# A fused Mamba-2 and RWKV block: dt projected in four column tiles, two dummy activations dropped, shorter skip, a residual add moved, and new orders on every engine

### Which function is being tuned?

```python
xn = layernorm(x)                                  # x: 32 sequences x 256 tokens x 128
# branch s: Mamba-2, on a second layer norm u = layernorm(xn) * gamma + beta
z, xs, Bm, Cm, dt = split(u @ W_in + b_in)         # 256, 256, 64, 64 and 8 (heads)
dt = softplus(dt + dt_bias)
decay = exp(dt * -exp(A_log))
h = decay * h + (dt * xs) outer Bm                 # per token, head, head_dim, state
y = (h . Cm + D_skip * xs) * silu(z)
s = xn + y @ W_out + b_out
# branch g: RWKV channel mix on xn and xn shifted by one token
xr, xk = mu_r * xn + (1 - mu_r) * xn_prev, mu_k * xn + (1 - mu_k) * xn_prev
g = silu(sigmoid(xr @ W_r.T) * (square(relu(xk @ W_k.T)) @ W_v.T))
out = x + s * g
```

### Which lines change?

The diff does five things beside a new order of the pieces on all four engines.

- dt is projected with the weights as the stationary operand, padded to 32 columns and placed in four 32-partition tiles, one for each tile of 128 tokens; ACT adds the bias on the way to SBUF (`dt_lines`), PE transposes it back, and ACT reads it as before. The bias matmul is gone.
- ACT's two dummy activations in each step (`do_warmE`, `do_warmS`) are gone.
- The skip `D_skip * xs`, four ACT operations of 256 columns in each step, becomes two of 512.
- The last addition to the residual (`add_residual` on DVE) becomes `do_final` on POOL.
- The prologue loads the weights in two parts, centres the first group on ACT and runs 20 matmuls on a constant before the inputs come; the last group is gated, projected and stored in two halves.

```diff
-            def project_dt(p, part):
-                if part == 0:
-                    dt_bias()
-                for t in range(2 * part, 2 * part + 2):
-                    last = mm(front[0][:, 32 + t * HEADS:32 + (t + 1) * HEADS], u_t[p][:, t * P:(t + 1) * P],
-                              w_in[:, W_XD + INNER:W_XD + XD], start=False, stop=True, skip_group_check=True)
+            def project_dt(p):
+                for t in range(TILES):
+                    last = mm(front[0][t * LINES:(t + 1) * LINES, 0:P], w_in[:, W_XD + INNER:W_XD + XD], u_t[p][:, t * P:(t + 1) * P],
+                              start=True, stop=True)
+                last.then_inc(dt_lines_ps, 1)
+
+            def transpose_dt(g):
+                pe.wait_ge(dt_lines_ready, g + 1)
+                nc.tensor.transpose(front[0][:, P:2 * P], dt_lines[:, :], eye[:, :]).then_inc(dt_ps, 1)
...
             def skip(p, c):
-                for r in range(2):
-                    last = fn(y_ps[r][:, c * 2 * P:(c + 1) * 2 * P].rearrange("p (q a j) -> p q a j", q=SEQS, a=2),
-                              xs_t[p][:, c, :].rearrange("p (q a r j) -> p q a r j", q=SEQS, a=2, r=2)[:, :, :, r, :],
-                              ACT.Copy, scale=colc[:, C_DSK + c:C_DSK + c + 1])
-                last.then_inc(skip_done, 1)
+                fn(y_all[:, :, c * 2 * P:(c + 1) * 2 * P].rearrange("p r (b j) -> p r b j", j=C),
+                   xs_t[p][:, c, :].rearrange("p (b r j) -> p r b j", r=2, j=C),
+                   ACT.Copy, scale=colc[:, C_DSK + c:C_DSK + c + 1]).then_inc(skip_done, 1)
...
+            def dt_from_lines(g):
+                act.wait_ge(dt_lines_ps, g + 1)
+                fn(dt_lines[:, :], front[0][:, 0:P], ACT.Identity, bias=bias_col[:, 8:9]).then_inc(dt_lines_ready, 1)
...
-            def do_warmE(s, p):
-                fn(table_warm[:, 1:2], neg_a[:, 0:1], ACT.Exp)
-            def do_warmS(s, p):
-                fn(table_warm[:, 0:1], neg_a[:, 0:1], ACT.Silu)
...
+            def do_final(s, p):
+                go = s - 2
+                pool.wait_ge(gated_out_ready, go + 1)
+                pool.wait_ge(residual_ready, go + 1)
+                x_o = x_all[:, bass.ds(go * TILES, TILES), :]
+                tt(x_o, gated_out[:, :].rearrange("p (t d) -> p t d", d=D), x_o, ALU.add).then_inc(final_ready, 1)
...
+            pe.wait_ge(setup_pool, 1)
+            for n in range(20):
+                mm(bcast[n % 2][:, :], share_b[:, :], share_b[:, :].unsqueeze(1).to_broadcast([BIAS_ROWS, TILES, P]), start=True, stop=True)
```

The start of ACT's list for one step, before and after, up to the first activation of the exponential's table (`tanh`):

```diff
-                do_xst0  do_xst1  do_ar  do_dtxr  do_xs0  do_normu0  do_xs1  do_normu1  do_bc  do_krelu
-                do_gate  do_g0  do_skip0  do_normx0  do_warmE  do_normx1  do_ut  do_tanh
+                do_ak  do_xst0  do_ar  do_xst1  do_gate  do_normu0  do_xs0  do_xs1  do_bc  do_normu1
+                do_krelu  do_skip0  do_dtxr  do_kact  do_g0  do_g1  do_normx0  do_ut  do_tanh
```

POOL's list for one step:

```diff
-                do_xc  do_rstd  do_split  do_resid  do_dtx1  do_dtxr  do_dtx0  do_yz2  do_gxn
+                do_xc  do_rstd  do_split  do_dtxr  do_resid  do_gxn  do_yz2  do_final  do_dtx0  do_dtx1
```

More of the change, by code:

```diff
@@ L20 @@
 TOK = TILES * P
-XD = INNER + HEADS
+LINES = 32
+XD = INNER + LINES
 EPS = 1e-5
@@ L138, in build @@
         bcast = [ctx.enter_context(nc.psum_tensor(f"bcast{i}", [P, 512], F32)) for i in range(2)]
-        y_ps = [ctx.enter_context(nc.psum_tensor(f"y_ps{i}", [P, 512], F32)) for i in range(2)]
+        y_all = ctx.enter_context(nc.psum_tensor("y_all", [P, 2, TOK], F32))
         misc = ctx.enter_context(nc.psum_tensor("misc", [P, 512], F32))
@@ L232, in _ @@
                     sp.dma_start(x_all[:, at, :], x_tiles[:, at, :]).then_inc(x_in[i], 16)
-            with sp.Fori(0, GROUPS, 1) as g:
+            with sp.Fori(0, GROUPS - 1, 1) as g:
                 sp.wait_ge(final_ready, g + 1)
@@ L236, in _ @@
                 sp.dma_start(out_tiles[:, at, :], x_all[:, at, :]).then_inc(stored, 16)
-            sp.wait_ge(stored, 16 * GROUPS)
+            for q in range(2):
+                at = (GROUPS - 1) * TILES + 2 * q
+                sp.wait_ge(final_ready, GROUPS + q)
+                sp.dma_start(out_tiles[:, at:at + 2, :], x_all[:, at:at + 2, :]).then_inc(stored, 16)
+            sp.wait_ge(stored, 16 * (GROUPS + 1))
         @block.tensor
@@ L251, in _ @@
                     mm(misc[q * STATE:(q + 1) * STATE, 2 + n:3 + n], wraw[:, at:at + STATE], beta, start=True, stop=True)
-            pe.wait_ge(setup_dve, 1)
-            mm(misc[:, P:P + HEADS], gated_xn[:, 0, :], wraw[:, W_XD + INNER:W_XD + XD], start=True, stop=True).then_inc(setup_pe, 1)
+            for m in range(TILES):
+                last = mm(misc[m * LINES:(m + 1) * LINES, 6:7], wraw[:, W_XD + INNER:W_XD + XD], beta, start=True, stop=True)
+            last.then_inc(setup_pe, 1)
             def spread(b, p, h):
@@ L347, in output, with last_output @@
                     last.then_inc(out_ps, 1)
+            def last_output(q):
+                to = (misc, front[0])[q]
+                mm(to[:, 0:2 * P], share_b[:, :], row_parts[:, :].unsqueeze(1).to_broadcast([BIAS_ROWS, 2, D]),
+                   start=True, stop=True, skip_group_check=True)
+                pe.wait_ge(yz_last_ready, q + 1)
+                for r in range(2):
+                    for c in range(HALVES):
+                        at = W_O + c * D
+                        last = mm(to[:, r * P:(r + 1) * P], yz[:, c, (2 * q + r) * P:(2 * q + r + 1) * P], wraw[:, at:at + D],
+                                  start=False, stop=True, skip_group_check=True)
+                last.then_inc(out_last_ps, 1)
             def output_bias():
-                mm(misc[:, :], share_b[:, :], row_parts[:, HEADS:HEADS + D].unsqueeze(1).to_broadcast([BIAS_ROWS, TILES, D]),
+                mm(misc[:, :], share_b[:, :], row_parts[:, :].unsqueeze(1).to_broadcast([BIAS_ROWS, TILES, D]),
                    start=True, stop=True, skip_group_check=True)
@@ L449, in do_mA1, with do_mB0, do_mB1, do_b1 @@
                 apply_masks(pb, 0, 1)
[L451 to L458, removed]
+            def do_mB0(s, p):
+                g, pb = s, 1 - p
+                pe.wait_ge(setup_dve, 1)
+                pe.wait_ge(masks_ready, g * 2)
+                apply_masks(pb, 1, 0)
+            def do_mB1(s, p):
+                pb = 1 - p
+                apply_masks(pb, 1, 1)
+            def do_b1(s, p):
+                gb, pb = s - 1, 1 - p
+                spread(gb, pb, 1)
+            def do_first(s, p):
+                project_dt(0)
+                transpose_dt(0)
+                pe.wait_ge(late_in, 64)
+                for c in range(HALVES):
+                    mm(y_all[:, c, :], sel[:, 0:P], sel[:, 0:TOK], start=True, stop=True)
             def do_xsT0(s, p):
@@ L498, in do_k, with do_out0 @@
                 mm(front[0][:, :], wraw[:, W_K:W_K + P], xk_t[:, :, :], start=True, stop=True).then_inc(k_ps, 1)
+            def do_out0(s, p):
+                full = False
+                go = s - 2
+                pe.wait_ge(rkv_ready, s if full else min(s, GROUPS))
+                pe.wait_ge(yz_first_ready, go + 1)
+                pe.wait_ge(yz_second_ready, go + 1)
+                output(go, p, 0)
             def do_G(s, p):
                 g = s
-                pe.wait_ge(setup_dve, 2)
+                pe.wait_ge(setup_dve, 1)
                 pe.wait_ge(xs_ready, g * 2 + 2)
@@ L505, in do_G, with do_out1 @@
                 products()
-            def do_b2(s, p):
-                gb, pb = s - 1, 1 - p
-                spread(gb, pb, 2)
+            def do_out1(s, p):
+                go = s - 2
+                output(go, p, 1)
             def do_r0(s, p):
@@ L520, in do_Tu @@
                 transpose_u(g + 1)
[L522 to L528, removed]
-            def do_b3(s, p):
-                gb, pb = s - 1, 1 - p
-                spread(gb, pb, 3)
-            def do_b4(s, p):
-                gb, pb = s - 1, 1 - p
-                spread(gb, pb, 4)
             def do_r1(s, p):
@@ L541, in do_r1, with do_b3, do_p, do_b4 @@
                 last.then_inc(r_ps, 1)
[L543 to L547, removed]
+            def do_b3(s, p):
+                gb, pb = s - 1, 1 - p
+                spread(gb, pb, 3)
+            def do_p(s, p):
+                n, f, b, o = stages(s)
+                gb, go, pb = s - 1, s - 2, 1 - p
+                if o:
+                    pe.wait_ge(gated_out_ready, go + 1)
+                else:
+                    pe.wait_ge(rkv_ready, gb + 1)
+                prefixes(pb)
+            def do_b4(s, p):
+                gb, pb = s - 1, 1 - p
+                spread(gb, pb, 4)
+            def do_dtn(s, p):
                 g = s
@@ L550, in do_dtn0, with do_off0, do_Tx, do_off1 @@
                 pe.wait_ge(ut_ready, g + 2)
-                project_dt(1 - p, 0)
-            def do_dtn1(s, p):
-                project_dt(1 - p, 1)
```

(227 more changed lines are left out.)

1135 lines of the change are left out of this document (494 added, 641 removed).

### What does the profiler show before the change?

How to read it: one execution, slowest core, us unless ns; L and a number is a source line. 1 busy time by engine, 2 the same in 40 slices (tenths; PEclk the granted TensorE clock), 3 DMA queues, 4 the chain that set the end, 5 groups by cost and what they waited for, 6 DMA issues and landing times.

```text
span 372.9 us, 11855 instructions
## 1 busy us (share of the span) xinstructions
PE 320.8 (86%) x4356; PEld 241.9 (65%) x4356; DVE 314.0 (84%) x817; ACT 301.6 (81%) x689; POOL 201.3 (54%) x286
## 2 busy tenths in 40 slices
PE   1989699897989899898989989898989979798673
PEld 1655577666676677767666667767766757667452
DVE  3665679799989979798998989798898979799894
ACT  2689788898989888888989898988989898878310
POOL 5354563836555583745556493745548384354601
PEclk9998879899999989899999999898999999999989
DMA  7561000001010000101010000101010000000001
GB/s 214 147 170 58 2 0 4 1 3 30 3 30 3 30 2 3 31 3 30 3 30 3 29 2 4 31 2 31 2 32 0 4 28 4 28 3 30 4 28 58
DMA packets 17815, 10.40 MB, mean 28 GB/s; under 512 B 736, under 2 KB 17504, under 8 KB 17760
## 3 DMA queue, kind: packets, MB, share of 16 engines
q1 hardware_dynamic: 17760, 9.66, 8.9%
HBM read 5.46 MB, written 4.19 MB: 26 GB/s over the span
## 4 chain that ended last, share of the span: by engine, by line
PE 58%; ACT 19%; issue 11%; POOL 5%; DVE 4%; DMA 1%; SPq 0%; ACTq 0%; POOLq 0%; DVEq 0%
PE front L264 9%; PE y_ps L295 8%; PE front L334 6%; ACT L1015 4%; POOL gated_xn L1422 4%; PE front L278 4%; ACT xn L887 4%; PE bcast L261 4%; PE misc L322 4%; PE front L357 4%; PE front L498 3%; PE front L271 3%; PE misc L458 3%; PE front L311 2%; ACT r_tanh L1029 2%
## 5 line engine op out<-in xcount | busy, mean ns | idle before, releaser
L1534 DVE TENSOR_TENSOR_SCAN bcast<-bcast,starts 128x384 f32<-128x384 f32 x128 | 122.2, 957 | 23.4 <-PE bcast L261 23.3
L1542 DVE TENSOR_TENSOR masks<-bcast,g_all 128x384 f32<-128x384 f32 x128 | 68.6, 546 | 0.6
L1407 POOL TENSOR_TENSOR dtx<-xs,dt 128x256 f32<-128x256 f32 x32 | 19.1, 618 | 74.3 <-DVE dt L1561 69.9
L261 PE MATMUL bcast<-decay_rows,sel 128*128 128x384 bf16 x128 | 41.8, 343 | 4.4 <-DVE masks L1542 4.0
L1338 POOL TENSOR_TENSOR xc<-x_all,mean 128x512 f32<-128x512 f32 x16 | 16.6, 1040 | 50.9 <-ACT xn L887 41.5
L334 PE MATMUL front<-u_t,w_in 128*128 128x256 f32 x128 | 41.0, 454 | 0.0
L295 PEld LDWEIGHTS y_ps<-masks,dtx 64*32 64x32 f32 x2048 | 28.5, 106 | 12.7 <-issue 12.3
L264 PE MATMUL front<-u_t,w_in 128*128 128x512 f32 x64 | 35.9, 650 | 0.0
L295 PE MATMUL y_ps<-masks,dtx 64*32 64x128 f32 (+1 forms) x2048 | 33.9, 248 | 1.3 <-DVE masks L1542 1.0
L344 PE MATMUL misc<-wraw,yz 128*128 128x128 f32 x256 | 34.5, 279 | 0.0
L344 PEld LDWEIGHTS misc<-wraw,yz 128*128 128x128 f32 x256 | 33.3, 196 | 0.6
(11 more groups left out here) (139 smaller groups left out, 872.2 us busy)
## 6 DMA issues: line engine op xcount, KB each, us to landing
x_all<-x SPq DMA_DIRECT2D x16, 256.0 KB, 2.8
out<-x_all SPq DMA_DIRECT2D x16, 256.0 KB, 2.2
wraw<-weights SPq DMA_DIRECT2D x1, 644.0 KB, 4.5
sel<-selectors SPq DMA_DIRECT2D x1, 320.0 KB, 5.1
triangles<-bf_consts SPq DMA_DIRECT2D x1, 128.0 KB, 4.6
rowc<-rows SPq DMA_DIRECT2D x1, 76.0 KB, 4.9
eye<-identity SPq DMA_DIRECT2D x1, 64.0 KB, 4.4
colc<-cols SPq DMA_DIRECT2D x1, 6.5 KB, 2.4
```

Of the source, the lines that this page charges most:

```text
L261: mm(bcast[h % 2][:, 0:WIDE], sel_head[:, h, :], decay_rows[p][:, :], start=True, stop=True).then_inc(bcast_ps, 1)
L1534: v.tensor_tensor_scan(bcast[h % 2][:, 0:WIDE], bcast[h % 2][:, 0:WIDE], starts[:, :, :].rearrange("p q i -> p (q i)"), 0.0, ALU.mult, ALU ...
L1542: v.tensor_tensor(masks[:, h, :].rearrange("p (q i) -> p q i", q=SEQS), bcast[h % 2][:, 0:WIDE].rearrange("p (q i) -> p q i", q=SEQS), g_a ...
```

### How long did it take before?

| what | value |
|---|---|
| time, median of 3 runs | 372.55 us (370.87 to 372.94) |
| the profiled execution's own time | 374.65 us |
| its span in the profile | 372.9 us |
| PE busy | 320.8 us (86%) |
| PEld busy | 241.9 us (65%) |
| DVE busy | 314.0 us (84%) |
| ACT busy | 301.6 us (81%) |
| POOL busy | 201.3 us (54%) |
| mean granted TensorE clock, share of full | 0.957 |
| chain that ended last | PE 58%, ACT 19%, issue 11%, POOL 5%, DVE 4%, DMA 1% |
| DMA share of 16 engines, in the loop (71 to 350 us) | 0.05 |

### Faster or slower?

New time over old: 0.900, so faster.

The changed kernel takes 335.37 us (334.83 to 335.51, 4 runs) against 372.75 us (370.87 to 373.43) for the kernel before beside it: a ratio of 0.900, 95% interval 0.897 to 0.904.

The account below looks back on a forecast made before the run. The prediction took PE, DVE and ACT to be close to full in the loop, with the idle left coming from waits between the lists. It summed 372.5 - 8 (loop) - 3 (ends) = 361.5 us, range 352 to 371.

Parts of the forecast that it names:

- the loads stay: ACT in each step: the table loads remain, since the functions still alternate; no gain was counted for them.
- their own 0.2 us each: ACT in each step: leaving out two dummy activations was counted as saving 0.2 us apiece.
- the sum for one step: Loop: all changes of work and order together were taken to save 0.5 us of a 20.5 us step.
- The work that it took off each engine: Each step: DVE loses 0.68 us; ACT saves about 0.5 us and two dummies, gains a 0.4 us copy; PE saves 0 to 0.6 us.
- the hand-over from gate through gated_xn: ACT to POOL to ACT, ahead of PE's transposes: the new order should take this 1.3 us off the chain.
- a longer path of dt: Each step: dt makes one more trip through ACT and PE, set against the gain from order without its own size.
- a small share of 8: Loop: 0.5 us a step was taken as 8 us over 16 groups; DVE's 0.68 us a step to POOL was one part.
- the slower case: Loop: dt's longer path and table loads inside the chain add 1 us a step, for 377 us; chance of slower 0.08.
- The ends: Opening and tail together: 3 us were to come off the kernel's time.
- The opening: Before the first matmul: with the row constants off the list it waits for, about 1.5 us comes back.
- working the last group in halves: Tail: the 1.80 us of output matmuls and the gating behind them run in halves, worth 1.5 us.
- The clock: PE in the loop: already at 0.98 of full, so nothing was to be had from it.

### Why was the prediction wrong in size?

**The main cause of the 37 us is the new order of the four lists together with operations that fit it: it took away the waits inside a step.** Over 15 steps the time fell by 38.7 us, and on DVE 30.3 us of that was idle and 8.4 us work. Operations and order had to change together; the new order alone, with the old operations, made the kernel 11 us slower. "New operations" in the table are dt in column tiles, the skip in two operations and no dummy activations:

| | old order | new order |
|---|---|---|
| old operations | 372.8 us | 383.9 us |
| new operations, last residual addition on DVE | 399.2 us | 347.3 us |
| new operations, that addition on POOL | 455.5 us | 335.4 us |

With the same operations the new order is worth 51.9 us in the middle row. That number holds for one placing of the new dt pieces in the old order (transpose and sums behind PE's transposes of xn), which made the old order worse; a better one was not tried. A fairer measure is an estimate: the old kernel with only its dummies left out took 369.3 us, and the new one with the same operations would take about 354.5 us, if its two other put-backs below (11.9 and 7.2 us) add up. By that the order is worth some 15 us. Which of the moves in the four lists gives them was not tested. The top left kernel has the old opening and tail, worth 0.8 us by the traces.

**The table load was the largest single piece.** The prediction said that the loads stay, since the functions alternate, and gave the dummies only their own 0.2 us each, although it had read one load of 1.28 us in the chain ahead of PE. The count did stay at 32; the place did not. The dummy called for the exponential's table ahead of u_t and tanh, and PE waited 21.6 us for tanh in the kernel before. The Trainium skill, in *ScalarE: Activation LUTs*, section "Table sets: the hidden batching unit", lists tanh in the set of exp. In this trace tanh also ran in the silu's set without a load, which the section doesn't list, and the load came 2.5 us after tanh's start, behind u_t, tanh, g_all and p_bc, which PE takes. With only the two dummies put back into the new kernel it took 362.4 us: 27 us for two activations of 0.2 us, with 23.0 us of PE waiting for tanh against 2.3 us. But taking the dummies out of the old kernel gave only 4.5 us (369.3 against 373.7 us): there the load landed ahead of g_all, for which PE then waited 9.2 us, and the other load ahead of z_silu, for which it waited 12.4 us. The load itself took 1283 ns, as the same page of the Trainium skill has it under "What ACT_TABLE_LOAD costs". The drain of about 1380 ns that it adds isn't seen here: from the end of dt_lines (172.35 us) to the start of the first exponential (173.67 us) there are 1.32 us in all.

**The step that failed was the sum for one step.** The prediction took 0.5 us off a step of 20.5 us; measured were 20.99 and 18.41 us, so 2.58 us. The work that it took off each engine was about right (measured: 0.56 us a step on DVE, 0.79 us on ACT). But it put the place of the table load at nothing, and what it did name for the order, 1.3 us for the hand-over from gate through gated_xn, it set against a longer path of dt that it gave no number, and ended at 0.5 us, less than that hand-over alone. The hand-over did leave the chain of waits; what it gave by itself was not measured. What bounds a gain from order is the idle of the full engines: in those 15 steps it was 29.9 us on PE, 36.9 us on ACT and 41.4 us on DVE before, and 8.1, 10.0 and 11.1 us after. With PE at 97%, DVE at 98% and ACT at 94% between 71 and 315 us the new lists left little of it.

**Moving the last residual addition to POOL was worth 12 us**, not just a small share of 8: with only that undone the kernel took 347.3 us. DVE's idle was gone, so that its 0.68 us a step came back as 0.70 us (a step of 19.11 against 18.41 us). In the old order the same move made the kernel 56 us slower (399.2 to 455.5 us), because DVE waited 90.5 us for it: there the next multiplication that needs it stands near the head of DVE's list, in the new order near the end.

**dt and skip gave 7 us**: with both in the old form (values of another bias in place of dt's own) the new kernel took 342.6 us. PE's share of it, in the chain of waits, is 0.89 and 0.19 us a step for the old matmuls and their bias, and for the new form 0.11 us for the transpose beside 0.43 us of matmuls where the chain has them, at 23.9 us. The longer path of dt through ACT, which the prediction feared for the slower case, cost nothing that shows in the new order, where PE waited 0.9 us in all for dt_lines. In the old order the fear was right: PE waited 33.3 us for g_all behind dt_lines and the load. The three put-backs (dummies, addition, dt and skip) come to 27.1 + 11.9 + 7.2 = 46.2 us, and all put back at once cost 48.5 us, so in the new order they nearly add up.

**The ends gave 0.8 us, not 3.** The opening brought 1.2 of the 1.5 us. In the tail, working the last group in halves should have brought 1.5 us and brought 0.3: from the end of the last mask matmuls to the end it was 8.66 us before and 8.36 us after, and the stretch from the last tanh to there grew by 0.6 us. The granted clock was 0.50 of full, 1.2 GHz, from 321 us to the end; in the four us ahead PE had been busy 0.8 us. So the output matmuls ran at that clock: sixteen took 1.80 us before; after, the two halves of eight took 2.08 and 1.72 us in the chain of waits. The kernel before had its dip too, to 0.50 from 355 to 357 us, but was back at 1.00 from 359 to 365 us, ahead of its output matmuls. The Trainium skill, *TensorE: Matmul & The Clock Gate*, section "Part 1: The HAM clock gate (the "warmup" mystery)", says that a gate sets the clock by how busy PE has been lately; the trace agrees with it here. A tail that keeps PE fed was not tried.

**The clock** was counted as having nothing to give in the loop, at 0.98. Over the 15 steps it went from 0.96 to 1.00. The same 128 projection matmuls of 256 columns kept PE busy for 41.0 us before and 34.3 us after, so part of PE's 16.9 us less work is clock; what it gave of the kernel's time is not separated from the rest. With the 20 early matmuls taken out it was 1.00 from 71 to 315 us as well, so those matmuls are not what holds it up. That the fuller lists do is likely and not shown.

### What carries over to other kernels?

When several engines are each about 90% busy, read the idle time of those engines as the bound on what a new order of the work can give, and do not size a reordering by the one hand-over that the chain shows: here 30 to 41 us were idle, and 22 to 30 us of that went. A table load belongs behind what another engine waits for: look which functions the loaded set already has, and let a dummy activation call for a table only where no one waits. A piece moved to an engine with room must be done there before the engine that takes its result gets to that point of its own list, or the two lists turn into a ring.

### What did the runs show of the hardware?

- tanh ran after silu without a table load. There were 32 loads of 1283 ns in either kernel, and no drain shows beside the one at 172.37 us (1.32 us from one activation's end to the next one's start).
- Four dt matmuls on 32 columns each, into four partition tiles, took PE 0.43 us in all at a clock of 1.00, in eight records of 285 ns that overlap; the old form, eight records of 256 ns, took 0.89 us.
- One ACT operation of 512 columns into both halves of one PSUM tensor took 696 ns, two of 256 columns took 2 x 485 ns, pipelined to 0.88 us.
- The granted clock was 0.50 in the last 12.4 us of the new kernel, after PE had been busy 0.8 of 4 us. It was 0.66 on the mean between 20 and 30 us without the early matmuls; with them it was 1.00 there.
